# A ten-slot pipeline of the last three stages with another order of work on three engines

### What does this kernel compute?

```python
x = L0_attn_x                                   # (8, 512, 256) float32
x = x + 0.5 * moe_ffn(layernorm(x))
x = x + attention(layernorm(x))
x = x + 0.5 * moe_ffn(layernorm(x))
x = x + 0.5 * lora_ffn(layernorm(x))            # stage A
x = x + mix(layernorm(x))                       # stage M
x = x + 0.5 * lora_ffn(layernorm(x))            # stage C, same weights as A

def lora_ffn(x):
    base = x @ W.T + b
    top, idx = top_k(x @ gate_w.T + gate_b, 2)
    gates = softmax(top)
    # for each expert e of 8, rank 16: (x @ lora_A[e].T) @ lora_B[e].T, the two chosen ones weighted by gates
    return base + lora_update

def mix(x):
    h = tanh(relu(rope(x @ W_Q)) + hh_b)
    y = groupnorm(h) * gn_weight + gn_bias      # 32 groups of 8 channels in each row
    return swapaxes(y, -2, -1).reshape(x.shape)
```

### Which lines change?

It reorders calls in the slot loops of TensorE, ScalarE and VectorE; every call is kept, and each engine does the same operations as before. The GpSimd and DMA programs are unchanged.

```diff
--- before.py
+++ after.py
@@ -1584,24 +1584,23 @@
             project_a("A", 0)
             for sl in range(SLOTS):
                 a, mx, c = stages(sl)
-                if a is not None:
-                    base("A", a)
                 if c is not None:
                     turn_x("C", c)
                 if a is not None:
+                    base("A", a)
                     turn_gated("A", a)
                 if c is not None:
                     project_a("C", c)
                 if a is not None:
                     lora("A", a)
+                if c is not None:
+                    base("C", c)
                 if sl + 1 < B:
                     turn_x("A", sl + 1)
-                if c is not None:
-                    base("C", c)
+                if a is not None:
+                    turn_x("M", a)
                 if mx is not None:
                     turn_mixed(mx)
-                if a is not None:
-                    turn_x("M", a)
                 if c is not None:
                     turn_gated("C", c)
                 if sl + 1 < B:
@@ -1671,30 +1670,30 @@
             turned("A", 0)
             for sl in range(SLOTS):
                 la, mx, lc = stages(sl)
+                if la is not None:
+                    gates("A", la)
                 if lc is not None:
                     turned("C", lc)
-                if la is not None:
-                    gates("A", la)
                 if mx is not None:
                     tanh(mx)
                 if la is not None:
                     gated("A", la)
                 if mx is not None:
                     squares(mx)
+                    root(mx)
                 if sl + 1 < B:
                     normal("A", sl + 1)
+                if lc is not None:
+                    gates("C", lc)
+                if la is not None:
+                    normal("M", la)
+                if sl + 1 < B:
                     turned("A", sl + 1)
                 if la is not None:
-                    normal("M", la)
-                if mx is not None:
-                    root(mx)
-                if lc is not None:
-                    gates("C", lc)
+                    turned("M", la)
                 if mx is not None:
                     for k in range(KT):
                         weighed(mx, k)
-                if la is not None:
-                    turned("M", la)
                 if lc is not None:
                     gated("C", lc)
                 if mx is not None:
@@ -1861,11 +1860,11 @@
                     centre(mx)
                 if sl + 1 < B:
                     spread("A", sl + 1)
+                if mx is not None:
+                    variance(mx)
                 if la is not None:
                     add("A", la)
                     spread("M", la)
-                if mx is not None:
-                    variance(mx)
                 if lc is not None:
                     gates1("C", lc)
                 if mx is not None:
```

### What does the profiler show before the change?

The page is one execution under the profiler, slowest core; times in us unless marked ns, Lnnn a source line. Parts: engine busy times, 40 slices in busy tenths (PEclk is TensorE's granted clock), DMA queues, the critical chain, the costliest instruction groups (busy, mean ns, idle before and its releaser), DMA issues. The chain is left out here.

```text
span 2292.4 us, 39606 instructions
## 1 busy us (share of the span) xinstructions
PE 2049.9 (89%) x10172; PEld 1329.1 (58%) x10173; DVE 1190.0 (52%) x3444; ACT 920.9 (40%) x2097; POOL 712.0 (31%) x828
## 2 busy tenths in 40 slices
PE   6999999999896699999997989999999998677767
PEld 4556777777553245555554555677777755556655
DVE  4542333333576577777764544333333366565664
ACT  1112333333473266666654111333333365344343
POOL 4776333333303111111100677533333300111010
PEclk9999999999997599999999999999999998887887
DMA  9523333333362433333321622333333353000000
GB/s 311 190 105 123 104 105 107 104 104 104 109 184 73 144 109 102 104 102 104 108 85 45 224 105 108 122 105 106 105 102 106 97 175 119 0 10 10 19 10 28
DMA packets 122859, 239.32 MB, mean 104 GB/s; under 512 B 21526, under 2 KB 88470, under 8 KB 120342
## 3 DMA queue, kind: packets, MB, share of 16 engines
q1 hardware_dynamic: 94102, 159.70, 23.2%
q0 software_dynamic: 27648, 77.89, 9.1%
q10 hardware_dynamic: 992, 0.27, 0.1%
HBM read 127.95 MB, written 109.45 MB: 104 GB/s over the span
## 5 line engine op out<-in xcount | busy, mean ns | idle before, releaser
L774 POOL DMA_INDIRECT choices_out<-work x288 | 276.1, 959 | 464.4 <-DVE work L729 454.9
L659 PE MATMUL bank<-w,work 128*128 x1152 | 391.6, 462 | 0.0
L676 PE MATMUL bank<-w,work 88*128 x1152 | 296.1, 379 | 0.0
L1306 DVE TENSOR_REDUCE work<-bank 128x1 f32<-128x384 f32 (+3 forms) x352 | 220.7, 637 | 113.1 <-PE bank L1048 112.4
L1219 ACT ACTIVATE work<-bank 128x512 f32<-128x512 f32 (+1 forms) x352 | 192.7, 555 | 161.9 <-PE bank L1080 158.7
L659 PEld LDWEIGHTS bank<-w,work 128*128 128x128 f32 x1152 | 195.8, 190 | 64.7
L343 PE MATMUL bank<-work,w 128*128 128x512 f32 x440 | 206.3, 620 | 1.5 <-ACT work L408 0.8
L693 ACT ACTIVATE work<-bank 128x256 f32<-128x256 f32 x288 | 110.3, 383 | 240.9 <-PE bank L642 222.1
L676 PEld LDWEIGHTS bank<-w,work 88*128 88x128 f32 x1152 | 195.6, 190 | 15.8
L358 PE MATMUL bank<-ws,work 128*128 128x256 f32 (+1 forms) x768 | 195.4, 400 | 6.3 <-DVE work L606 6.3
L725 DVE TENSOR_TENSOR work<-work,bank 128x176 f32<-128x176 f32 x288 | 97.1, 337 | 186.1 <-ACT work L702 185.4
(11 more groups left out here) (238 smaller groups left out, 3432.2 us busy)
## 6 DMA issues: line engine op xcount, KB each, us to landing
work<-slots_in SPq DMA_DIRECT2D x288, 136.0 KB, 2.2
work<-choices_out SPq DMA_DIRECT2D x64, 512.0 KB, 4.1
pieces<-work SPq DMA_DIRECT2D x96, 256.0 KB, 3.7
w<-pieces SPq DMA_DIRECT2D x64, 384.0 KB
w<-in_w SPq DMA_DIRECT2D x2, 5632.0 KB
w<-in_w SPq DMA_DIRECT2D x2, 2816.0 KB
choices_out<-work POOLq DMA_INDIRECT x288
X<-in_L_attn_x SPq DMA_DIRECT2D x8, 512.0 KB, 9.7
```

Source lines behind the costliest of these rows:

```text
L659: m = t.matmul(bank[2 + r % 2][:, 0:2 * I], xT[:, r % 2, k * P:(k + 1) * P], w13[:, k, bass.ds(expert[r] * (2 * I), 2 * I)], start=(k == 0 ...
L676: m = t.matmul(bank[6 + h][:, 0:E], hT[:, h, c * P:(c + 1) * P], w2[0:HK, c, bass.ds(expert[r - 2] * E, E)], start=(c == 0), stop=(c == 1))
L774: g.indirect_dma_start(YT[:, :], bass.IndirectOffsetOnAxis(yidx[:, (r - 2) % UNROLL:(r - 2) % UNROLL + 1], 0), ys[:, q, :], None).then_inc ...
L1306: v.tensor_reduce(nmx[:, n, hs[0]:hs[0] + len(hs)], max_bank(m, r)[:, 0:len(hs) * w].rearrange("p (h k) -> p h k", k=w), AX_X, ALU.max, ne ...
```

### How long did it take before?

| what | value |
|---|---|
| median of 3 runs | 2290.24 us |
| the profiled execution, own time | 2294.27 us |
| its span in the profile | 2292.4 us |
| TensorE busy, whole span | 2049.9 us (89%) |
| VectorE busy | 1190.0 us (52%) |
| ScalarE busy | 920.9 us (40%) |
| granted TensorE clock, mean | 0.942 |

### Did it help?

The edit saved 3.3% of the run time.

The kernel takes 2215.50 us (median of 4 runs, 2211.97 to 2217.73) against 2291.55 us (2287.91 to 2294.90) before: a ratio of 0.9668, with a 95% interval of 0.9654 to 0.9683. The profiled execution has a span of 2214.0 us (before 2292.4), and the granted clock has a mean of 0.961 (before 0.942).

A forecast was written before the change was run, and what follows sets the result against it. The prediction took the order in which engines wait for each other to bound a slot. Five full slots at 9.5 us (47.5), about 6 from slots 1 and 7, less about 1 in slot 0: 52 off 2290, so 2238 us, between 2222 and 2262.

The forecast's parts named there:

- What bounds a slot: Last stage, full slot of 41.00 us: no engine fills it; the order in which engines wait for each other bounds it.
- The waits: TensorE, full slot: waits tied to `gates A`, `turn_x A` and `turn_mixed` go, 9.1 us; 7.1 after a new wait.
- The new wait of `base C` for `add A`: TensorE, full slot: `base C` follows `lora A` directly and will wait about 2 us for `add A`.
- The clock, 2.4 us of a slot: TensorE, full slot: granted clock 0.83; short waits bring most of the 2.4 GHz level back, an estimated 2.4 us.
- the five full slots: Last stage: 9.5 us saved in each of the five full slots, 47.5 us.
- Slots 1 and 7: Last stage, slots where part of the work is missing: about 6 us more saved from them.
- Slot 0: First slot of the last stage: loses about 1 us, as `turned A` stands behind `normal M`.
- Slots 8 and 9: End of the last stage: they keep their order; no saving was listed for them.
- The way to a slower kernel: ScalarE's waits for `root` and `normal M` become the longer chain, 1 us more a slot: 2296 us; chance of slower 0.03.

### Why the prediction missed: the direction held, two terms were less than half of what was measured

**The main cause.** The gain comes from the waits of TensorE within a slot of the ten-slot pipeline, and from the clock that they had pulled down. A full slot fell from 41.00 to 28.77 us. In it TensorE's idle time fell from 9.85 to 2.86 us, and its busy time, for the same operations, from 31.15 to 25.91 us, as the granted clock rose from 0.83 to 1.00. With the order of the kernel before left as it was, and TensorE's waits filled with work that computes nothing, a slot at clock 1.00 took 36.95 us (with longer fillers, less the delay that they cause, an estimated 36.8). So 4.05 us of a slot are the clock's own, and the other 8.2, down to 28.77, need the new order.

**What bounds a slot: right.** The prediction said that no engine fills a slot, and that the order in which they wait for each other sets it. VectorE's and ScalarE's busy times did not move (25.1 to 25.1, 17.5 to 17.0 us), and the slot lost 30% of its length.

**The waits: right in kind, and the size in part by luck.** The prediction took away three waits of TensorE, 9.1 us together, and put about 2 us for a new one against them. TensorE's idle time fell by 6.99 us of a slot, where 7.1 was forecast. The waits of 2.81 us ahead of `turn_gated A`, of 2.63 ahead of `turn_x A` and of 3.68 ahead of `turn_mixed` went to none. The new wait of `base C` for `add A` is 1.32 us, not 2; two more that the prediction left out, 0.70 ahead of `turn_x C` and 0.84 ahead of `turn_x M`, came, and one of 0.73 ahead of `turn_gated C` that it left out as well went. These nearly cancel. The three waits weren't three equal gains, though. With the change of the first alone undone (`base A` ahead of `turn_x C`, `turned C` ahead of `gates A`) the kernel took 2237.2 us and a slot 4.0 us more; with variance and root late again 2243.6 us and 3.9 more; with `turn_x A` ahead of `base C` again 2213.4 us, the same as the whole change, since its wait of 1.99 us only took the place of two others. With both the first of these edits and the late variance and root, a slot took 36.67 us, which is still 4.3 under the 41.00 of before.

**The clock, 2.4 us of a slot: the step that failed in the full slots.** The prediction expected "most of the 2.4 GHz level back" and put "an estimated 2.4 us of a slot" on it. TensorE's busy time fell by 5.24 us, more than twice that; in the order of before with its waits filled, 4.05 us reach the end of the slot without any new order. The trace before held the size. Behind its waits `turn_mixed` took 1.97 us against 1.04 after, `turn_x M` 1.91 against 1.06, the two `turn_gated` 1.12 and 1.09 against 0.66 and 0.63, and the sixteen matmuls of the two `project_a` 3.06 and 3.81 against 2.02 each: 5.5 us together. The prediction gave no working for its 2.4. Over the five full slots the forecast was 47.5 us and the measurement 58.7.

The Trainium skill, in TensorE: Matmul & The Clock Gate, section "What's actually happening", says that the array's clock has two levels and nothing between, set by how busy the array has been. The trace agrees on the levels: the same eight transposes take 1.06 us at a granted clock of 1.00 and, with variance and root late, 1.94 just behind a wait of 3.79 us, and a mean such as 0.83 is then a mix of the two.

**Slots 1 and 7: the other step that failed.** The prediction put "about 6 more" on the two together. They gave 3.9 and 13.7 us, 17.6 together. Slot 7 gave most of it. This row of the timeline before is its `turn_mixed`:

```profile
2234.38 1.97 PE L1580 MATMUL bank<-ident,work 128*128 128x128 f32 x8 [6.13 <-DVE work L1843]
```

TensorE waited 6.13 us there, against 3.68 in a full slot (slot 7 has no `turn_x A`). The slot's mean clock was 0.79. After, the slot's idle time fell by 7.3 us and the busy time by 6.4, at clock 1.00. The prediction priced this slot below a full one because part of its work is missing. But the missing work took no wait with it: the two waits of 2.81 and 6.13 us come to 8.9 us, as the three of a full slot come to 9.1; only their places differ. Slot 1 gave only 3.9 us: its idle time fell by 4.4, but its clock stayed low (0.82, before 0.78) and its busy time did not fall.

**Slot 0: right.** It was to lose about 1 us, as `turned A` stands behind `normal M`. It lost 0.6: `turn_x M` waits 5.71 us where it waited 4.67, and 0.4 us of busy time came back. **Slots 8 and 9** kept their order and were given nothing; they gave 1.4 us, with the clock at 0.84 instead of 0.79.

**The way to a slower kernel did not happen.** ScalarE was to wait for `root` before `normal A` and for `normal M` before `turned A`, and this was to become the longer chain. But the variance is early too, so `root` waits 0.26 us; the second half shows only in the 0.84 us that `turn_x M` waits, to start 0.1 us after the end of `turned A`.

Together: 11.2 us too little for the full slots and 11.6 for slots 1 and 7, beside 2.7 us in slots 8 and 9 and ahead of the stage and 0.4 in slot 0, make the gap of 26 us between the 52 that were forecast and the 78.4 us of the two spans (76 of the medians).

### What carries over to other kernels?

Where TensorE waits some 3 us several times in a loop, price the work behind each wait at its full-speed duration too: the time saved is the wait and the halved speed behind it, and here the second was a third of the gain. Look at the first and last iterations by their own rows, since less work there need not mean shorter waits: slot 7 gained 13.7 us, more than a full slot. Undo the parts of a reordering singly and in pairs: `base C` ahead of `turn_x A` was worth 0.4 us of a slot beside the rest of the change, but with the other two parts undone, it and the move of `turn_x M` ahead of `turn_mixed` were worth 4.3 together. And undo every piece: that move was never undone by itself, so its share is open.

### What did the hardware show beyond that?

A wait of given length does not fix what the clock does. With TensorE's waits filled with work that computes nothing, a wait of 2.34 us was followed by eight transposes of 1.93 us in one slot and of 1.09 in the next. With `base A` ahead of `turn_x C` again, a wait of 2.81 us was followed, behind four transposes, by sixteen matmuls that took 3.83 or 3.04 us, and 2.02 at clock 1.00. After the whole change, with no wait over 1.32 us in a slot, the clock stayed at 1.00 for four slots on end.

A float32 matmul of 128 columns took twice a transpose of the same size: 3.74 us and 32 records for 16 matmuls, 1.91 us and 16 records for 16 transposes, both in a slot at clock 1.00.

The Trainium skill, in TensorE: Matmul & The Clock Gate, section "Part 4: PE-mode transpose", says that the full clock does not engage for transposes. Here the measurement decides otherwise for transposes among matmuls: eight took 1.04 to 1.10 us at clock 1.00 and 1.91 to 1.97 at the lower level. Whether transposes keep the clock up by themselves no run here shows.

Loading ScalarE's tables took 1.28 us each time. The Trainium skill, in ScalarE: Activation LUTs, section "What ACT_TABLE_LOAD costs", has about 1283 ns for it, and the trace agrees; with variance and root late, one of these loads stood between `root` and `turned A` and was part of the 3.79 us wait.
